# First attention of a perceiver kernel: fp32 products on small arrays of TensorE in place of split fp32r products

## What was changed

- Scores: each head's queries are repeated four times along the partitions (four groups of 32 rows hold the 32 columns of a pair of heads, one head's half zeroed by `half_mask`), and the keys are turned so that group j holds the keys of bank j. One head's scores are four plain fp32 products of 32 rows and 512 columns, one for each bank.
- GpSimd reorders queries and context rows for this (`q_rows`, `key_rows`); TensorE turns them (`turn_q`, `turn_keys`), for the second batch between the heads of the first.
- Softmax: each half of the keys has its own maximum; the sums and weights of the halves are combined for all heads of a batch at once (`combine_first`, `combine_second`).
- Weighing: one head at a time, 16 fp32 products of 32 weight columns and 128 columns; product j of a run writes output partitions 32j to 32j+31. `a_finish` adds the four groups with one product.
- Turned probabilities are copied once, one bank by ScalarE and the other by VectorE, without a low part.
- `build_kT` of the second batch moves behind the last head; the small attention's steps come some heads later, and its probabilities are masked in place.

The core of the diff, TensorE's list first:

```diff
+            def turn_q(m):
+                b, half = m // 2, m % 2
+                pe.wait_ge(s.reordered, b + 1)
+                if m >= 2:
+                    pe.wait_ge(s.qpad_act, m - 1)
+                    pe.wait_ge(s.qpad_dve, m - 1)
+                for j in range(4):
+                    p = 4 * half + j
+                    t = nc.tensor.transpose(tp[:, half, j * P:(j + 1) * P], q_rows[:, b, p, :, :].rearrange("n g d -> n (g d)"),
+                                            ident[:])
+                t.then_inc(s.qT_psum, 1)
+
+            def turn_keys(b, p, bank):
+                pe.wait_ge(s.reordered, B + 4 * (b + 1))
+                for j in range(4):
+                    t = nc.tensor.transpose(bank[:, j * P:(j + 1) * P], key_rows[:, j, p, :, :].rearrange("n g d -> n (g d)"),
+                                            ident[:])
+                t.then_inc(s.kq_psum, 1)
...
-                    m = split_mm(ps[:, cols], qpad[:, k, 0, :], qpad[:, k, 1, :],
-                                 kT_hi[b][:, k, cols], kT_lo[b][:, k, cols], start=True, stop=True)
+            def a_scores(u):
+                b, h = u // HEADS, u % HEADS
+                if u == 0:
+                    pe.wait_ge(s.g_read, 4)
+                else:
+                    pe.wait_ge(s.probs_ready, 2 * u)
+                if b and h % 2 == 0:
+                    pe.wait_ge(s.kq_act, PAIRS // 2 + h // 2 + 1)
+                for j in range(4):
+                    rows = slice(j * PD, (j + 1) * PD)
+                    m = mm(ps[:, j * BANK:(j + 1) * BANK], qpad[rows, b, h // 2, h % 2, :], kq[b][rows, h // 2, :],
+                           start=True, stop=True)
+                m.then_inc(s.scores_ready, 1)
...
+            def a_turn(n):
+                pe.wait_ge(s.probs_ready, n + 1)
+                for step in range(2):
+                    if n:
+                        pe.wait_ge((s.pt_act, s.pt_dve)[step], n)
                     for j in range(4):
-                        at = (4 * step + j) * P
-                        m = nc.tensor.transpose(tp[:, step % 2, j * P:(j + 1) * P], probs[:, at:at + P], ident[:])
+                        at = (8 * (n % 2) + 4 * step + j) * P
+                        m = nc.tensor.transpose(tp[:, step, j * P:(j + 1) * P], probs[:, at:at + P], ident[:])
                     m.then_inc(s.pt_psum, 1)
...
-                            for part in (aT_p_hi, aT_p_lo):
-                                m = mm(op[0:4 * HD, 0:2 * P], c_pair[:, t, :], part[:, t, :, :],
-                                       start=t == 0 and part is aT_p_hi, stop=t == NT - 1 and part is aT_p_lo)
+            def a_weigh(u):
+                b, h = u // HEADS, u % HEADS
+                pe.wait_ge(s.pt_act, 2 * u + 2)
+                pe.wait_ge(s.pt_dve, 2 * u + 2)
+                if u:
+                    pe.wait_ge(s.fin_read, u)
+                for r in range(4):
+                    for j in range(4):
+                        t = 8 * (j // 2) + 2 * r + j % 2
+                        m = mm(op[j * PD:(j + 1) * PD, 0:P], ctx_t[:, b, t, h // 2 * PD:(h // 2 + 1) * PD], aT[:, u % 2, t, :],
+                               start=r == 0, stop=r == 3)
+                m.then_inc(s.pv_done, 1)
+
+            def a_finish(u):
+                if u == 0:
+                    pe.wait_ge(s.mask_ready, 2)
+                pe.wait_ge(s.pv_copied, u + 1)
+                mm(op[:, P:P + PD], a_out[:], sel[:, u % 2, :, :].rearrange("p f d -> p (f d)"), start=True, stop=True
+                   ).then_inc(s.fin_psum, 1)
+
+            def a_body(u):
+                b, h = u // HEADS, u % HEADS
+                a_turn(2 * u)
+                if u:
+                    a_weigh(u - 1)
+                if b == 0 and 4 <= h < 4 + PAIRS:
+                    pe.wait_ge(s.z_read, h + 1)
+                    turn_keys(1, h - 4, mp)
+                if u + 1 < B * HEADS:
+                    a_scores(u + 1)
+                a_turn(2 * u + 1)
+                if u:
+                    a_finish(u - 1)
                 if b == 0:
+                    if 4 <= h < 4 + PAIRS:
+                        pe.wait_ge(s.kq_act, PAIRS // 2 + h - 3)
+                    key_norm(0, h + 1)
+                else:
+                    b_step(h)
...
+            a_weigh(B * HEADS - 1)
+            pe.wait_ge(s.probs_ready, UNITS)
+            build_kT(1, ctx_t[:, 1, :, :], range(4))
+            a_finish(B * HEADS - 1)
+            b_turn_out(0)
+            build_kT(1, ctx_t[:, 1, :, :], range(4, KT_COUNT))
             b_project_out(0)
```

ScalarE's and VectorE's lists:

```diff
+            def a_exp(n):
+                b, h, half = n // (2 * HEADS), n // 2 % HEADS, n % 2
+                act.wait_ge(s.max_ready, n + 1)
+                if n >= 2:
+                    act.wait_ge(s.pt_psum, 2 * n - 2)
+                cols = slice(half * KEYS // 2, (half + 1) * KEYS // 2)
+                sc.activation(probs[:, cols], ps[:, cols], ACT.Exp, bias=n_max[:, b, h, half:half + 1],
+                              accum_out=a_sum[:, b, h, half:half + 1]).then_inc(s.probs_ready, 1)
...
+            def a_body(u):
+                b, h = u // HEADS, u % HEADS
+                a_copy_pt(2 * u)
+                if u:
+                    copy_sums(u - 1)
+                if b == 0 and 4 <= h < 4 + PAIRS:
+                    copy_keys(1, h - 4, mp[:])
...
+                a_copy_pt(2 * u + 1)
+                if u + 1 < B * HEADS:
+                    a_exp(2 * u + 2)
+                    a_exp(2 * u + 3)
...
+            def a_max(n):
+                b, h, half = n // (2 * HEADS), n // 2 % HEADS, n % 2
+                dve.wait_ge(s.scores_ready, n // 2 + 1)
+                if half:
+                    step(v.copy_predicated(ps[:, MASK_AT:TXT], future[:].bitcast(U32), fill[:]))
+                v.tensor_reduce(n_max[:, b, h, half:half + 1], ps[:, half * KEYS // 2:(half + 1) * KEYS // 2], X_AXIS, ALU.max,
+                                negate=True).then_inc(s.max_ready, 1)
...
+            def a_body(u):
+                b, h = u // HEADS, u % HEADS
+                a_copy_pt(2 * u)
+                if u + 1 < B * HEADS:
+                    a_max(2 * u + 2)
+                a_copy_pt(2 * u + 1)
+                if u + 1 < B * HEADS:
+                    a_max(2 * u + 3)
+                if u:
+                    take_sums(u - 1)
+                if b == 0:
+                    take_norm(0, h + 1)
+                else:
+                    b_step(h)
```

More of the change, by code:

```diff
@@ L86, in perceiver_kernel @@
         kT_lo0 = sb("kT_lo0", [P, DC, KEYS], F32R, keys)
+        q_rows = sb("q_rows", [P, B, PAIRS, 4, PD], F32, shared)
+        shared.close()
+        kq1 = sb("kq1", [P, PAIRS, BANK], F32, shared)
+        shared.close()
         kT_lo1 = sb("kT_lo1", [P, DC, KEYS], F32R, keys)
+        kq = [kq0, kq1]
         kT_hi, kT_lo = [kT_hi0, kT_hi1], [kT_lo0, kT_lo1]
@@ L166, in perceiver_kernel @@
         gate = sb("gate", [P, B], F32, early)
+        key_rows = sb("key_rows", [P, 4, PAIRS, 4, PD], F32, shared)
+        shared.close()
+        bufs = [attention_buffers(0, early), second_b]
         early.close()
@@ L442, in _ @@
             gp = nc.gpsimd
+            pool.wait_ge(s.ln_done, 1)
+            for b in range(B):
+                gp.tensor_copy(q_rows[:, b, :, :, :],
+                               hn[:, b, :].rearrange("n (p d) -> n p d", d=PD).unsqueeze(2).to_broadcast([P, PAIRS, 4, PD])
+                               ).then_inc(s.reordered, 1)
+            for b in range(B):
+                pool.wait_ge((s.ctx_in0, s.ctx_in1)[b], 80)
+                if b:
+                    pool.wait_ge(s.kq_psum, PAIRS)
+                source = ctx_t[:, b, :, :].rearrange("n (g j) (p d) -> n j p g d", j=4, d=PD)
+                for j in range(4):
+                    gp.tensor_copy(key_rows[:, j, :, :, :], source[:, j, :, :, :]).then_inc(s.reordered, 1)
             def mask_tail(b):
@@ L479, in b_mask @@
                 pool.wait_ge(s.b_sq, 2 * c + 2)
-                gp.tensor_tensor(bufs[0].attn_m[:, c * HPC:(c + 1) * HPC, :], bufs[0].attn[:, 0, :, :],
+                gp.tensor_tensor(bufs[0].attn[:, c * HPC:(c + 1) * HPC, :], bufs[0].attn[:, c * HPC:(c + 1) * HPC, :],
                                  tril[:].unsqueeze(1).to_broadcast([P, HPC, P]), ALU.mult).then_inc(s.b_attn, 1)
[L483 to L503, removed]
+            b_diag(0)
+            b_diag(1)
+            b_mask(0)
+            b_mask(1)
             def split_lo(b):
@@ L614, in build_kT @@
                     m.then_inc(s.kt_psum, 1)
+            def turn_q(m):
[15 more added lines that the diff above has]
+                t.then_inc(s.kq_psum, 1)
             pe.wait_ge(s.tp_zero, 1)
+            for m in range(2 * B):
+                turn_q(m)
             pe.wait_ge(s.ctx_in0, 80)
             build_kT(0, ctx_t[:, 0, :, :])
-            pe.wait_ge(s.kt_hi, KT_COUNT)
-            pe.wait_ge(s.kt_lo, KT_COUNT)
```

(185 more changed lines are left out.)

300 lines of the change are left out of this document (53 added, 247 removed).

## The computation

```python
qh, kh = heads(layer_norm(x)), heads(ctx)              # (B, 16, 128, 16), (B, 16, 2048, 16)
scores = einsum("bhqd,bhkd->bhqk", qh, kh) / sqrt(16)
causal = ki <= qi + (2048 - 128)
attn = softmax(where(causal, scores, -10000.0), axis=-1)
x = x + einsum("bhqk,bhkd->bhqd", attn, vh)            # vh is kh
# then: a small attention over x, experts, a cross attention with 2048-wide
# projections (16 heads of 128), another small attention and a gated FFN
```

## Baseline

| | us |
|---|---|
| time before, median of 3 runs | 1031.24 (1030.52 to 1032.03) |
| profiled execution, its own time | 1027.88 |
| its span | 1025.8 |
| PE, weight loads, DVE, ACT, POOL busy | 920.7, 821.7, 576.5, 485.8, 390.0 |
| mean granted TensorE clock | 0.959 |

### Its profile

How to read it: one execution, slowest core, us unless ns; L and a number is a source line. 1 busy time by engine, 2 the same in 40 slices (tenths; PEclk the granted TensorE clock), 3 DMA queues, 4 the chain that set the end, 5 groups by cost and what they waited for, 6 DMA issues and landing times.

```text
span 1025.8 us, 17313 instructions
## 1 busy us (share of the span) xinstructions
PE 920.7 (90%) x6021; PEld 821.7 (80%) x6021; DVE 576.5 (56%) x1464; ACT 485.8 (47%) x833; POOL 390.0 (38%) x666
## 2 busy tenths in 40 slices
PE   3978999978889978688999999999999999999856
PEld 3967887867776866568999999999999999999745
DVE  5237777757877656545454554554555445455544
ACT  3434555555655421256554454544545445455422
POOL 0002212121123200177777777777777772000000
PEclk9989999999999997699999999999999999999977
DMA  4560000000000000520111111111101110104000
GB/s 156 185 222 1 1 1 1 2 1 1 1 1 1 2 1 0 201 98 21 33 31 39 46 36 33 31 39 46 41 28 36 33 46 28 29 7 133 27 0 11
DMA packets 35037, 42.27 MB, mean 41 GB/s; under 512 B 4496, under 2 KB 28848, under 8 KB 34096
## 3 DMA queue, kind: packets, MB, share of 16 engines
q1 hardware_dynamic: 30768, 32.77, 10.2%
q0 software_dynamic: 1920, 4.72, 1.5%
q10 hardware_dynamic: 2304, 4.20, 1.1%
HBM read 33.53 MB, written 8.14 MB: 41 GB/s over the span
## 4 chain that ended last, share of the span: by engine, by line
PE 51%; DVE 2%; ACT 1%; issue 0%; DVEq 0%
PE ps_output L593 6%; PE ps_output L594 6%; PE ps_output L595 6%; PE ps_scores L595 6%; PE ps_scores L594 6%; PE ps_scores L593 5%; PE ps_transposed L1047 5%; PE ps_misc L1082 3%; PE ps_misc L979 3%; PE ps_misc L1091 1%; PE ps_misc L1072 1%; PE ps_scores L1208 1%; PE ps_transposed L986 0%; PE ps_scores L1242 0%; PE ps_output L1261 0%
## 5 line engine op out<-in xcount | busy, mean ns | idle before, releaser
L593 PE MATMUL ps_output<-c_hi,pT_hi 128*128 128x256 f32 x512 | 151.8, 296 | 0.1
L594 PE MATMUL ps_output<-c_hi,pT_lo 128*128 128x256 f32 x512 | 144.5, 282 | 0.0
L595 PE MATMUL ps_output<-c_lo,pT_hi 128*128 128x256 f32 x512 | 144.2, 282 | 0.0
L1352 ACT ACTIVATE aT_p_hi<-ps_transposed 128x512 fp32r<-128x512 f32 x128 | 71.5, 596 | 112.8 <-PE ps_transposed L822 111.8
L593 PE MATMUL ps_scores<-kT_hi,f_hi 128*128 128x512 f32 (+1 forms) x320 | 116.7, 365 | 1.3 <-DVE scores L1943 1.1
L595 PE MATMUL ps_scores<-kT_lo,f_hi 128*128 128x512 f32 (+1 forms) x320 | 113.0, 353 | 0.0
L594 PE MATMUL ps_scores<-kT_hi,f_lo 128*128 128x512 f32 (+1 forms) x320 | 112.6, 352 | 0.0
L1775 DVE TENSOR_TENSOR aT_p_lo<-ps_transposed,aT_p_hi 128x512 fp32r<-128x512 f32 x128 | 82.1, 683 | 47.0 <-ACT aT_p_hi L1352 47.0
L1428 ACT ACTIVATE ps_scores<-ps_scores,bt 128x1024 f32<-128x1024 f32 x32 | 34.8, 1087 | 136.5 <-PE ps_scores L595 136.5
L1765 DVE TENSOR_REDUCE part_max<-ps_scores 128x1 f32<-128x512 f32 (+1 forms) x96 | 82.7, 866 | 27.0 <-PE ps_scores L595 25.8
L593 PEld LDWEIGHTS ps_output<-c_hi,pT_hi 128*128 128x128 f32 x512 | 96.8, 189 | 1.1 <-issue 0.3
(11 more groups left out here) (356 smaller groups left out, 2300.6 us busy)
## 6 DMA issues: line engine op xcount, KB each, us to landing
scratch_kw<-kst ACTq DMA_DIRECT2D x16, 256.0 KB, 3.3
kwT<-scratch_kw SPq DMA_DIRECT2D x16, 256.0 KB, 2.7
ctx_t<-in_ctx_dram SPq DMA_DIRECT2D x2, 1664.0 KB
gw<-in_L_xattn_k_w_dram SPq DMA_DIRECT2D x8, 256.0 KB, 3.1
gw<-in_L_xattn_ki_w_dram SPq DMA_DIRECT2D x8, 256.0 KB, 4.0
qw<-in_L_xattn_q_w_dram SPq DMA_DIRECT2D x1, 2048.0 KB, 7.7
r_bc<-scratch_r SPq DMA_DIRECT2D x2, 1024.0 KB, 5.6
vw<-in_L_xattn_v_w_dram SPq DMA_DIRECT2D x16, 128.0 KB, 2.2
```

The lines of the kernel that those rows point to most:

```text
L593: mm(o, l_hi, r_hi, start=start, stop=False, skip_group_check=not group)
L594: mm(o, l_lo, r_hi, start=False, stop=False, skip_group_check=not group)
L595: return mm(o, l_hi, r_lo, start=False, stop=stop, skip_group_check=not group)
L1352: sc.activation(aT_p_hi[:, 4 * step:4 * step + 4, k, :], tp[:, step % 2, :].rearrange("p (t n) -> p t n", n=P), ACT.Copy).then_inc(s.pt_hi, 1)
```

## Forecast, written ahead of the run

The prediction took engines waiting for each other in the first attention's head loop as the bound: 5.1 us plus scores, likeliest head 7.3 us, 1.3 x 32 = 41 us saved, 1031 - 41 = 990 us, range 945 to 1050.

## On the chip

New time over old: 0.9164, so faster.

The kernel after takes 945.75 us (median of 4 runs, 940.2 to 947.84) against 1030.95 before: ratio 0.9164, 95% interval 0.912 to 0.9208. That is 85 us less, twice the 41 that were forecast, and just inside the range at its lower end. The profiled execution took 947.71 us; its span is 80.0 us shorter than the span before.

The account below looks back on a forecast made before the run.

Parts of the forecast that it names:

- The bound: First attention's loop over heads: no engine's alone; scores, maximum, exponential and split copies wait for each other, 8.6 us a head.
- the scores laid at a compromise: A head's four fp32 score products: likeliest head laid between 6.1 and 7.6 us, at 7.3, saving 41 us.
- hand-overs: Waits between engines in the new head loop: some 0.6 us a head, by estimate.
- the staggered case: Scores, each second pass beside the next group's first: 2.5 us, a head 7.6, or 8 if weighing delays the next scores.
- the side-by-side case: Scores, four fp32 products side by side in four row groups: 1.0 us, a head 6.1.
- The rest of the sum: Head loop besides scores: maximum 1.22, copy 0.68, mask 0.29, maximum 1.22, exponential 1.11, hand-overs 0.6: 5.1 us.
- the dropped second step of the copies: Copy of turned probabilities loses its second, dependent step: 596 ns on ScalarE, then 683 on VectorE.
- What was counted as nothing: Reordering and turning keys replaces the pause before first scores; second batch's key turning moves to the end: both nothing.
- The danger named: Groups run one after another: scores 4 x 1.0, weighing 3.9 us, head near 11, about 1100 us; slower 0.24.

## Review

### Why the prediction was right in direction and half in size

**Main cause.** One head of the first attention is a loop in which each engine waits for the next: scores, maximum, exponential, turn of the probabilities, weighing. The change cut it from 8.35 us on average to 5.79 (6.34 in the eight heads that turn keys beside it). From the first scores to the last weighing the time fell from 294.3 to 200.6 us: 77 us by the shorter heads and 17 by a pause between the batches that is gone. Two parts carry the shorter heads. First, the four row groups and the four column groups of TensorE work side by side: with all scores put on one row group the four products took 3.69 us instead of 1.14 and the kernel 1064 us; with the weighing also ordered so that neighbours share a group it took 1092, 6% above the kernel before. Second, a maximum for each half lets the first half go on to exponential, turn and weighing while the second is still masked: with the first exponential made to wait for both maxima the kernel took 1044 us, 1% above before. Neither part is the cause alone, and their losses must not be added to explain 85 us: each undone by itself costs more than the whole gain, part of it through the clock.

**The bound: right.** The prediction said that no engine bounds the loop but the waiting of one for the other. The trace after shows the same loop with shorter links.

**The step that failed: the scores laid at a compromise.** The prediction had three cases for the four fp32 products: 1.0 us side by side and a head of 6.1 us, 2.5 us if each second pass only overlapped the next group's first (a head of 7.6), 4 us one after another. It set the likeliest head between the first two, at 7.3 us, which gives the scores 2.2 us, and so the saving at 41 us. The products took 1.14 us: the first passes of all four groups start together and the second passes follow about 0.5 us later, four and four. Neither the staggered case nor the side-by-side case had a measurement behind it. With its own case of 6.1 us the sum would have been 2.5 x 32 = 80 us and about 951, against 945.75 measured. That this comes so near is partly luck: the heads gave 77 us, the pause 17 more, and 14 went back around the loop. The Trainium skill, TensorEngine Tiling (Array Packing), Overview, gives up to four times the rate for a dimension of 32. The runs here show 3.69 / 1.14 = 3.2 times. The Trainium skill, TensorE: Matmul & The Clock Gate, Part 3, section Measured speedup vs the span model, has 3.07 for four row tiles of 512 columns, which is near it.

**The rest of the sum: a real path with hand-overs too long, and one path left out.** Besides the scores the prediction added both maxima, the mask, a copy, one exponential and 0.6 us of hand-overs, 5.1 us. That is the chain through the second half, and it does close the loop: where no keys are turned, the weight loads of the next scores waited for the second exponential. With scores of 1.14 its links add up to 5.66 us, and the head took 5.79, so the hand-overs came to 0.13 us and not 0.6. The chain through the first half, with turn (1.03 us) and weighing (1.04), was not summed. That it is just as long, 5.79 us, is a coincidence that kept the omission out of the number: with only the order of the weighing products changed, a head took 7.14 us although nothing in the summed chain had changed.

**The copies: on the path, but the dropped dependency worth little.** The prediction named the dropped second step of the copies as one of three places of the gain. With VectorE's copy again made to wait for ScalarE's the kernel took 953.8 us, 8 more, and a head 0.12 us more. VectorE's copy lies on the second half's chain, but it could start no more than 0.11 us earlier without that wait, because VectorE works on the first maximum until then. What the high and low parts themselves cost before was not tried by itself.

**What was counted as nothing: nearly so in the sum.** Reordering and turning the keys put the first scores 2.6 us later. The pause between the batches was worth 17 us, and the second batch's key turning, now behind the last head, gave 10 back. The three together gained some 4 us.

**The danger named, groups one after another: real but not the case.** It was put near 1100 us; with both sets of products held to one group at a time as far as the order allows, the kernel took 1092. The number agrees in part by luck: the heads took 9.7 to 10.3 us at the full clock, not 11, and some 22 us of that run go with the lower granted clock.

### What to carry to other kernels

In a loop in which each engine waits for the next, walk once round from an event to its repetition and add what lies between; every microsecond taken from a link that all paths share counts for every turn of the loop. Look for a second path before you trust the sum: here two paths end together, so shortening the weighing or the second maximum alone would leave most heads as long as they are (read from the waits, not tried by a run). Small contractions on separate row or column groups of TensorE were worth two to three times here, if neighbours in the list sit on different groups: the same 16 products in another order took 2.46 us instead of 1.08. Where a term has two cases far apart and no measurement to choose between them, a number in the middle is the one value that neither case gives.

### What the runs showed of the hardware

- Four fp32 products of 32 rows and 512 columns on four row groups take 1.14 us, on one group 3.69 (3.2 times); 16 products of 32 output columns, groups alternating, 1.08 us, and group by group 2.46.
- The granted clock (a mean over stretches at 2.4 and at 1.2 GHz) fell with products that hold only one row group at a time, although PE shows them as busy: 0.83 with 227 of 240 us busy, against 0.99 with 145 of 170 us busy when the four groups ran together. About 37 us of that run's time go with it, by subtraction. With the weighing products also one group after another it was 0.90 with 281 of 300 us busy. That the single group is the reason was not tried by itself.
- It was also 0.83, from 100 to 340 us, when TensorE idled some 2.7 us in a head before its turn; the turn behind such a wait took 1.84 us in one head (at 166.88) and 1.09, as at the full clock, in the head before it.
